# Feed-forward: one 512-column matmul for two of 256 in the second product, halves added on VectorE

**Profiler page.** How to read it: one execution, slowest core, us unless ns; L and a number is a source line. 1 busy time by engine, 2 the same in 40 slices (tenths; PEclk the granted TensorE clock), 3 DMA queues, 4 the chain that set the end, 5 groups by cost and what they waited for, 6 DMA issues and landing times.

```text
span 982.3 us, 37927 instructions
## 1 busy us (share of the span) xinstructions
PE 896.7 (91%) x14920; PEld 785.3 (80%) x14920; DVE 708.9 (72%) x1760; ACT 568.3 (58%) x1358; POOL 292.7 (30%) x344
## 2 busy tenths in 40 slices
PE   4889889888888898889789999999999999999996
PEld 2777777777777777777667899999999999999996
DVE  4898889989888988989766765555555555555554
ACT  3776777777777777777655556333333333444442
POOL 3464556556556555556350000000000000000000
PEclk9999999999999999999999999999999999999999
DMA  6311111111111111110039890111111111111101
GB/s 179 81 42 33 32 43 32 32 43 32 32 43 32 32 43 32 32 43 21 4 98 231 220 223 23 43 43 43 59 48 43 43 43 43 43 43 43 44 22 43
DMA packets 35337, 56.53 MB, mean 58 GB/s; under 512 B 3684, under 2 KB 28900, under 8 KB 35300
## 3 DMA queue, kind: packets, MB, share of 16 engines
q1 hardware_dynamic: 35300, 56.02, 19.9%
HBM read 39.22 MB, written 8.39 MB: 48 GB/s over the span
## 4 chain that ended last, share of the span: by engine, by line
issue 56%; DVE 26%; PE 13%; DVEq 3%; DMA 0%; POOL 0%; ACT 0%; SPq 0%; POOLq 0%
DVE scores_sb L656 7%; PE psum L816 5%; DVE scratch L581 5%; PE psum L865 4%; DVE q_norm L687 3%; DVE state_sb L596 2%; DVE stream L643 2%; PE psum L858 2%; DVE den L680 2%; PE psum L871 2%; DVE q_norm L678 1%; DVE den_inv L685 1%; DVE den_max L683 1%; DVE scratch L577 1%; DVEq L577 1%
## 5 line engine op out<-in xcount | busy, mean ns | idle before, releaser
L530 ACT ACTIVATE split_store<-psum 128x512 fp32r<-128x512 f32 x128 | 76.8, 600 | 209.2 <-PE psum L816 209.0
L816 PE MATMUL psum<-wqkv_hl,split_store 128*128 128x512 f32 (+1 forms) x768 | 171.8, 360 | 19.1 <-DVE wqkv_hl L563 9.1
L816 PE MATMUL psum<-w_hl,split_store 128*128 128x256 f32 x1536 | 187.9, 284 | 0.0
L816 PEld LDWEIGHTS psum<-w_hl,split_store 128*128 128x128 f32 x1536 | 185.2, 192 | 0.1
L816 PE MATMUL psum<-wqkv_hl,w_hl 128*128 128x512 f32 x768 | 181.7, 395 | 0.0
L816 PEld LDWEIGHTS psum<-wqkv_hl,w_hl 128*128 128x128 f32 x768 | 143.2, 188 | 33.3
L816 PEld LDWEIGHTS psum<-wqkv_hl,split_store 128*128 128x128 f32 x768 | 120.5, 194 | 38.8 <-issue 16.4
L373 POOL TENSOR_TENSOR rstd<-var,exponent 128x4 f32<-128x4 f32 x16 | 16.1, 1009 | 447.2 <-DVE var L635 447.2
L786 DVE TENSOR_TENSOR split_store<-scratch,split_store 128x512 fp32r<-128x512 f32 x128 | 88.6, 692 | 67.6 <-ACT scratch L534 67.5
L995 PE MATMUL psum<-split_store 128*128 128x256 f32 (+1 forms) x576 | 93.5, 324 | 4.0 <-DVE split_store L722 2.3
L995 PEld LDWEIGHTS psum<-split_store 128*128 128x128 f32 x576 | 82.4, 192 | 14.9 <-DVE split_store L722 5.6
(11 more groups left out here) (96 smaller groups left out, 1506.6 us busy)
## 6 DMA issues: line engine op xcount, KB each, us to landing
slot<-factors SPq DMA_DIRECT2D x64, 320.0 KB, 4.7
xT_in<-xT SPq DMA_DIRECT2D x64, 128.0 KB, 2.0
stream<-x SPq DMA_DIRECT2D x64, 128.0 KB, 2.1
scratch<-stream SPq DMA_DIRECT2D x16, 512.0 KB, 2.9
out<-stream SPq DMA_DIRECT2D x16, 512.0 KB, 2.9
slot<-w_qkv SPq DMA_DIRECT2D x2, 384.0 KB, 3.8
slot<-w_out SPq DMA_DIRECT2D x1, 256.0 KB, 4.4
const_sb<-consts SPq DMA_DIRECT2D x1, 161.0 KB, 4.4
```

Of the source, the lines that this page charges most:

```text
L530: copy(hT_hl[:, 0, f, :], bank[f % RING], ACT.Gelu_apprx_tanh)
L816: product = mm(to, left[a], right[b], start=start and first and i == 0, stop=(last and i == 2) or not start, skip_group_check=not start)
```

**Old kernel.**

| what | value |
|---|---|
| median of 3 runs | 986.04 us |
| profiled execution | 984.18 us |
| its span | 982.3 us |
| TensorE matmuls busy | 896.7 us (91%) |
| VectorE busy | 708.9 us (72%) |
| ScalarE busy | 568.3 us (58%) |
| second product's matmuls, 256 columns (line 816) | 1536, 187.9 us |
| first product's matmuls, 512 columns (line 816) | 768, 181.7 us |
| addition of a tile (line 795) | 64, 27.2 us, 425 ns each |

**Reference program.**

```python
# x: (8, 1024, 256) = 8192 tokens, 64 tiles of 128 tokens
x = layernorm(x + linear_attention(x, w_qkv, w_out))
W1 = sum of 32 weighted low-rank products    # 256 x 1024
W2 = sum of 32 weighted low-rank products    # 1024 x 256
h = gelu(x @ W1)
x = layernorm(x + h @ W2)                    # h @ W2 is the second product
```

**Modification.** The second product's high x high and high x low matmuls become one of 512 columns: its moving operand is the high and the low part of a block of `W2` side by side, read as two strips of 256 columns. The low x high matmul adds into the second half of the bank. VectorE adds first the second half and then the first half to the residual row, with a wait between the two.

```diff
@@ VectorE, group_step
                     dve.wait_ge(y2_psum, n + 1)
                     dve.wait_ge(x1_ready, n + 1)
+                    nc.vector.tensor_tensor(row, bank[6 + j % 2][:, DIM:2 * DIM], row, ALU.add).then_inc(y2_small, 1)
+                    dve.wait_ge(y2_small, n + 1)
                     nc.vector.tensor_tensor(row, bank[6 + j % 2][:, 0:DIM], row, ALU.add).then_inc(y2_added, 1)
                     fence(y2_added, n + 1)
@@ TensorE, group_step
                         if j == 0:
 
                             pe.wait_ge(h_low, g * FB + f + 1)
-                        last = split_product(bank[6 + j % 2][:, 0:DIM], [hT_hl[:, i, f, j * P:(j + 1) * P] for i in range(2)],
-                                             [w2_hl[:, i, f, :] for i in range(2)], first=(f == 0), last=(f == FB - 1))
+
+                        to = bank[6 + j % 2]
+                        high, low = (hT_hl[:, i, f, j * P:(j + 1) * P] for i in range(2))
+                        mm(to.rearrange("p (a n) -> p a n", a=2), high, w2_hl[:, :, f, :], start=(f == 0), stop=True,
+                           skip_group_check=True)
+                        last = mm(to[:, DIM:2 * DIM], low, w2_hl[:, 0, f, :], start=False, stop=True, skip_group_check=True)
                     last.then_inc(y2_psum, 1)
```

More of the change, by code:

```diff
@@ L186, in build_program @@
              "w2_high", "w2_low", "var1_ready", "rstd1_ready"))
-        (x1_ready, x1_copied, x1T_psum, x1T_high, x1T_low, h_psum, h_act, h_low, y2_psum, y2_added,
+        (x1_ready, x1_copied, x1T_psum, x1T_high, x1T_low, h_psum, h_act, h_low, y2_psum, y2_small, y2_added,
          stats2_ready, var2_ready, rstd2_ready, result_ready, stored) = (sem(n) for n in (
              "x1_ready", "x1_copied", "x1T_psum", "x1T_high", "x1T_low", "h_psum", "h_act",
-             "h_low", "y2_psum", "y2_added", "stats2_ready", "var2_ready", "rstd2_ready", "result_ready",
+             "h_low", "y2_psum", "y2_small", "y2_added", "stats2_ready", "var2_ready", "rstd2_ready", "result_ready",
              "stored"))
```

**Outcome.** New time over old: 0.9962, so close to no change.

The kernel after took 981.10 us (median of 9 runs, 978.91 to 982.45), the kernel before, in 9 runs, 984.68 us (981.67 to 987.11). The ratio is 0.9962, with a 95% interval of 0.9947 to 0.9978: faster by 2.2 to 5.2 us.

What follows compares the result with a forecast made beforehand. TensorE was taken to bound the feed-forward stage, where the change acts. A gain of 3.4 us from merged matmuls less 0.5 us for the last tile's addition gave -2.9 us: 983.1 us, range 980.3 to 986.2.

Steps and rivals of the forecast that it cites:

- which side of 0.3%: Whole kernel: gain right at the 0.3% bound; chances 0.46 faster, 0.44 within 0.3%, 0.10 slower.
- TensorE bounds the feed-forward stage: Feed-forward: TensorE's matmuls run without idle time; VectorE waits 0.65 us before the second tile's addition, 1.93 before the third's.
- The gain of 6.7 ns for each pair: Second product: two 256-column matmuls cost 240.0 ns, one of 512 costs 233.3; 512 blocks gain 3.4 us.
- VectorE's 64 further additions: Feed-forward: additions of 0.42 us, 0.46 with the wait, hidden inside groups; only the last tile's shows, +0.46 us.
- The strongest way to the other side: Second product: reading weights as two far-apart strips costs each 512-column matmul over 13 ns; kernel ends near 989.5 us.
- a start and a weight load that go: Second product: one matmul start and one weight load of every three go, while no columns are taken away.

**Why the prediction was right, and where it was off.**

The forecast was 983.1 us, faster by 2.9 us, with 980.3 to 986.2 as the range; the kernel takes 981.10 us, and is faster by 2.2 to 5.2 us. It was faster, as forecast, and in the range. On which side of 0.3% it would come out the forecast left open (0.46 for faster, 0.44 for within 0.3%), and that it came out above is in part luck: the traces give 2.75 us, 0.28%, the timed ratio 0.38%, and its interval, 0.22 to 0.53%, lies on both sides of the bound.

The main cause, shown: one matmul of 512 columns costs less than two of 256 on the same weights. With it a feed-forward group takes 23.370 us in place of 23.573; with the merged matmul alone split again, and VectorE's two additions kept, it took 23.573 us, and the kernel 984.50 us against 984.75 before. Sixteen groups give 3.25 us.

- That TensorE bounds the feed-forward stage, so that every nanosecond of its stream counts: right. Its matmuls in the second product have no idle time before or after, and VectorE waits for it 1.41 us before the third tile's addition.
- The gain of 6.7 ns for each pair, 3.4 us in all, from matmuls of the same stage: right in kind, and some 5% too large. It is 6.3 ns, 3.25 us. The 120.0 ns of a 256-column matmul were read from the distance of two of VectorE's additions, whose times are given to 0.01 us; 15 whole groups are the better ruler.
- That VectorE's 64 further additions stay hidden inside the groups and only the last one shows, for 0.46 us: right, at 0.48 us. With the second half's addition left out of all 64 tiles a group still took 23.370 us, and the stage got 0.51 us shorter. VectorE itself has little left at one place: of the 0.65 us that it waited before the second tile's addition, 0.14 us remains. TensorE would not feel a small delay there, as the forecast said: it needs the bank again only after the next tile, whose addition comes 2.81 us later.
- The strongest way to the other side, a price of over 13 ns for reading the weights as two strips: it didn't come. Such a seam would have turned the 6.7 ns of gain into a loss, and a group would have been longer than 23.573 us; it is 23.370, and the gain on a block within 0.4 ns of what matmuls that read one strip gave. (With 13 ns on each matmul and the last addition, the sum for this case is +3.7 us, or 989.7 us, where the forecast wrote 989.5.)
- Of the 2.0 us between 983.1 and 981.10, 1.4 us is the kernel before, whose median was 986.04 us in the 3 runs that the forecast started from and 984.68 us in 9. The traces account for 2.75 us of the change; the timed median of 3.6 us is larger by 0.8, which the interval covers.

What a saved start is made of stays open. The forecast took it as a start and a weight load that go. As a fixed price for each start it can't be carried to smaller matmuls: four of 128 columns in place of one of 512 cost 210 ns more for each block (a tile's second product has 8), where a fixed 6.5 ns would have cost 20. In that run the weight loads started nearly evenly, 113 ns apart on average, and the matmuls unevenly, 60 to 170 ns, which points to the loads as what set the pace. Which part of the 6.3 ns is the load and which the start was not tried.

The Trainium skill, "TensorE: Matmul & The Clock Gate", section "LDWEIGHTS (loading the stationary operand)", gives a load in ns as its columns divided by 1.2, an estimate of 107 ns for 128 columns; the 113 ns between loads in the run with four of 128 is near it, 6 ns more. By the same page of the Trainium skill, section "Back-to-back issue gap", an isolated matmul costs its columns at 2.4 GHz and 2.5 ns. If that held in this stream, a merged pair would save 2.5 ns, an estimate of 1.3 us for 512 pairs; here the distances were 120.0 and 233.3 ns and the saving 6.3 ns, 3.25 us, and the measurement decides.

**What to carry to other kernels.**

Where two matmuls in a dense stream share their weights, and their moving operands can be read as one of 512 columns, merging them is worth a few nanoseconds each (6.3 here), since the columns stay. The extra addition of the halves fell on an engine that waits, and cost its 0.5 us only once, at the end. With 128 columns it is another matter: there splitting one matmul into four cost 210 ns a block, and the weight loads seem to set the pace. For a change of 0.3% in a stage that repeats, measure the period of the stage in the trace over many repeats: it came out equal to 0.001 us between executions of kernels whose whole times scatter by 3 to 7 us.

**What was not expected of the hardware.**

Matmuls of 128 columns in a dense stream were no cheaper than the load of their weights: 113 ns from load to load in the run with four of 128, against 120 ns for matmuls of 256 columns. The transposes of the kernel before, also 128 columns with a load each, showed much the same: eight of them take 1.03 us and one 0.27 us, so they start (1.03 - 0.27) / 7 = 0.109 us apart. And the period of a feed-forward group was the same to the last digit in different executions (23.573 us in two kernels, 23.370 us in two others), while the time at which the stage began went from 596.08 to 603.12 us: in these four executions the spread of the whole comes mostly from what runs ahead of the stage.
